# Attention of 64-wide heads: probabilities multiplied by inverse row sums on GpSimd, ahead of their transposes

## The diff under test

In 64-wide layers VectorE takes the reciprocals of the row sums of `s - 1` in step `s`, behind the maxima of `s` and ahead of the copy of the transposed probabilities. GpSimd multiplies the probabilities in place, in two instructions (one for each half of the queries, both heads). TensorE waits for both before it transposes. The spread sums, their transposes and the late multiplication are left out; ScalarE copies the value products straight to where the output projection reads them.

```diff
--- before.py
+++ after.py
@@ -46,6 +46,7 @@
         self.NC = self.inner // P
         self.CS = self.per // 2
         self.wide = dh == 16 and not normed
+        self.scaled = dh == 64
         self.G = heads // 2
         self.NS = 2 * self.G
         self.TB = P if selected else S
@@ -657,7 +658,15 @@
                             i = nc.gpsimd.tensor_tensor(v, v, bv, ALU.add)
                         i.then_inc(k.rexp_ready, 1)
                     return
-                for n in range(L.NS // L.CS):
+                for u in range(L.NS if L.scaled else 0):
+                    pool.wait_ge(k.rsum_ready, u + 1)
+                    for q in range(L.nt):
+                        keys = P * (q + 1) if masked else L.TB
+                        probs = k.Pb[:, u % 2, :, 0:keys].rearrange("p (j q) n -> p j q n", j=2)[:, :, q, :]
+                        each = k.rs[:, u, :].rearrange("p (j q) -> p j q", j=2)[:, :, q]
+                        nc.gpsimd.tensor_tensor(probs, probs, each.unsqueeze(2).to_broadcast([P, 2, keys]),
+                                                ALU.mult).then_inc(k.rexp_ready, 1)
+                for n in range(0 if L.scaled else L.NS // L.CS):
                     pool.wait_ge(k.rsum_ready, n + 1)
                     if n >= 2:
                         pool.wait_ge(k.r_ready, n - 1)
@@ -738,6 +747,11 @@
                     if 0 <= u < L.NS and u % L.CS == L.CS - 1:
                         n = u // L.CS
                         act.wait_ge(k.av_ready, u + 1)
+                        if L.scaled:
+                            a, c = divmod(n, L.NC)
+                            nc.scalar.activation(OT[:, c, a * L.TB:(a + 1) * L.TB], k.ps[:, 6, 0:L.TB],
+                                                 ACT.Copy).then_inc(k.o_copied, 1)
+                            continue
                         if n >= 2:
                             act.wait_ge(k.av_normed, n - 1)
                         nc.scalar.activation(k.ob[:, n % 2, 0:L.TB], k.ps[:, 6, 0:L.TB], ACT.Copy).then_inc(k.o_copied, 1)
@@ -823,7 +837,10 @@
                         copies(pe, N - 2)
                     if 0 <= u < L.NS:
                         for j in range(2):
-                            pe.wait_ge(k.probs_ready, L.E * u + (j + 1) * L.nt)
+                            if L.scaled:
+                                pe.wait_ge(k.rexp_ready, L.nt * (u + 1))
+                            else:
+                                pe.wait_ge(k.probs_ready, L.E * u + (j + 1) * L.nt)
                             if u >= 1:
                                 pe.wait_ge(k.pT_copied_a if j else k.pT_copied_v, u)
                             for kt, qt in tiles:
@@ -833,7 +850,10 @@
                             i.then_inc(k.pT_ready, 1)
                     for a in range(2):
                         if s == START[a]:
-                            pe.wait_ge(*used)
+                            if L.scaled:
+                                pe.wait_ge(k.o_copied, L.NC * (a + 1))
+                            if used:
+                                pe.wait_ge(*used)
                             for q in range(L.nt):
                                 for c in range(L.NC):
                                     o = a * L.TB + q * P
@@ -871,7 +891,7 @@
                                 i = nc.tensor.matmul(out, v, k.PT[:, u % 2, j, kt * L.TB:(kt + 1) * L.TB - q0],
                                                      start=start, stop=stop, skip_group_check=True)
                         i.then_inc(k.av_ready, 1)
-                        if last:
+                        if last and not L.scaled:
                             if used:
                                 pe.wait_ge(*used)
                             pe.wait_ge(k.rexp_ready, L.nt * (n + 1))
@@ -995,12 +1015,15 @@
                             nc.vector.tensor_reduce(k.nm[:, s, 2 * j:2 * j + L.nt], src, AX.X, ALU.max,
                                                     negate=True).then_inc(k.negmax_ready, 1)
                     u = s - 1
+                    if L.scaled and 0 <= u < L.NS:
+                        dve.wait_ge(k.probs_ready, L.E * (u + 1))
+                        nc.vector.reciprocal(k.rs[:, u, :], k.sums[:, u, :]).then_inc(k.rsum_ready, 1)
                     if 0 <= u < L.NS:
                         dve.wait_ge(k.pT_ready, 2 * u + 1)
                         if u >= 2:
                             dve.wait_ge(k.av_ready, u - 1)
                         nc.vector.tensor_copy(seen(k.PT[:, u % 2, 0, :]), seen(k.ps[:, 4, :])).then_inc(k.pT_copied_v, 1)
-                    if 0 <= u < L.NS and u % L.CS == L.CS - 1:
+                    if 0 <= u < L.NS and u % L.CS == L.CS - 1 and not L.scaled:
                         n = u // L.CS
                         dve.wait_ge(k.probs_ready, L.E * (u + 1))
                         rv, sm = (x[:, n * L.CS:(n + 1) * L.CS, :].rearrange("p s (j q) -> p (s j) q", j=2)[:, :, 0:L.nt]
```

## What the kernel has to compute

```python
q = (x @ Wq).reshape(b, sq, 16, 64).transpose(0, 2, 1, 3)
k = (context @ Wk).reshape(b, -1, 16, 64).transpose(0, 2, 1, 3)
v = (context @ Wv).reshape(b, -1, 16, 64).transpose(0, 2, 1, 3)
sim = jnp.einsum('bhid,bhjd->bhij', q, k) * 64 ** -0.5
attn = jax.nn.softmax(sim, axis=-1)
out = jnp.einsum('bhij,bhjd->bhid', attn, v)
return out.transpose(0, 2, 1, 3).reshape(b, sq, 1024) @ Wo + bo
```

## Baseline

| | before |
|---|---|
| time of one launch, median of three | 3962.49 us |
| the profiled execution: span | 3959.3 us |
| TensorE (PE) busy | 3480.0 us, 88% |
| TensorE weight loads (PEld) busy | 2445.6 us, 62% |
| VectorE (DVE) busy | 1860.7 us, 47% |
| ScalarE (ACT) busy | 1487.1 us, 38% |
| GpSimd (POOL) busy | 348.6 us, 9% |

### One profiled run, no edit

One profiled execution on the slowest core, in us unless ns is written; L12 is line 12 of the kernel. 1 busy time (PEld: TensorE's weight loads), 2 busy tenths in 40 slices (PEclk: granted clock), 3 DMA queues, 4 the chain that ended last, 5 costly groups with the idle time before them and its releaser, 6 DMA issues. The chain is left out here.

```text
span 3959.3 us, 50295 instructions
## 1 busy us (share of the span) xinstructions
PE 3480.0 (88%) x16860; PEld 2445.6 (62%) x16860; DVE 1860.7 (47%) x4553; ACT 1487.1 (38%) x4840; POOL 348.6 (9%) x734
## 2 busy tenths in 40 slices
PE   7999976888999996689999999989999999972994
PEld 6787654555566765568886667664566665651663
DVE  5655675444444545555554445515444553543001
ACT  4554533333334443345554434400234443430110
POOL 1000001000000100000000001000001100114003
PEclk9999987888999998899999999998999999995997
DMA  1000001000000000010000000040000000013112
GB/s 46 0 0 16 8 16 44 0 0 0 17 4 4 4 0 14 0 44 0 0 0 26 4 4 4 0 191 0 23 1 0 0 0 10 4 65 153 48 59 75
DMA packets 18573, 87.51 MB, mean 22 GB/s; under 512 B 2287, under 2 KB 10702, under 8 KB 15041
## 3 DMA queue, kind: packets, MB, share of 16 engines
q1 hardware_dynamic: 15424, 79.03, 5.3%
q0 software_dynamic: 3072, 7.50, 0.7%
HBM read 72.74 MB, written 14.68 MB: 22 GB/s over the span
## 5 line engine op out<-in xcount | busy, mean ns | idle before, releaser
L726 ACT ACTIVATE Pb<-ps,nm 128x256 f32<-128x256 f32 (+1 forms) x1664 | 726.8, 448 | 801.9 <-DVE nm L995 742.0
L815 PE MATMUL ps<-work 128*128 128x256 f32 (+1 forms) x3328 | 730.8, 356 | 0.9 <-ACT work L695 0.8
L995 DVE TENSOR_REDUCE nm<-ps 128x2 f32<-128x512 f32 (+1 forms) x896 | 548.6, 630 | 211.8 <-PE ps L815 206.7
L815 PEld LDWEIGHTS ps<-work 128*128 128x128 f32 x3328 | 563.0, 191 | 82.5 <-issue 8.7
L871 PE MATMUL ps<-PT,work 128*64 128x256 f32 (+4 forms) x3328 | 517.2, 363 | 2.0
L831 PE MATMUL ps<-ident,Pb 128*128 128x128 f32 x2944 | 409.9, 274 | 20.2 <-ACT PT L735 13.8
L871 PEld LDWEIGHTS ps<-PT,work 128*64 128x64 f32 (+2 forms) x3328 | 337.1, 155 | 101.2 <-issue 42.8
L831 PEld LDWEIGHTS ps<-ident,Pb 128*128 128x128 f32 x2944 | 347.5, 141 | 75.6 <-ACT Pb L726 25.5
L666 POOL COPY rexp<-rs 128x128 f32<-128x128 f32 x560 | 151.0, 298 | 2327.7 <-DVE rs L1008 2313.5
L778 PE MATMUL ps<-hT,arena 128*128 128x512 f32 (+1 forms) x576 | 276.8, 640 | 72.0 <-PEq L197 69.8
L726 ACT ACTIVATION_READ_ACCUMULATOR Pb<-ps,nm 128x1 f32 x1664 | 335.4, 202 | 0.0
(11 more groups left out here) (245 smaller groups left out, 3702.9 us busy)
## 6 DMA issues: line engine op xcount, KB each, us to landing
work<-moe SPq DMA_DIRECT2D x10, 2048.0 KB, 27.3
arena<-moe SPq DMA_DIRECT2D x6, 2048.0 KB, 14.4
arena<-w SPq DMA_DIRECT2D x2, 4224.0 KB, 13.2
cT<-ctxT SPq DMA_DIRECT2D x16, 384.0 KB, 3.4
arena<-w SPq DMA_DIRECT2D x1, 4096.0 KB, 13.5
xb<-work SPq DMA_DIRECT2D x2, 2048.0 KB, 9.1
Pb<-xb SPq DMA_DIRECT2D x8, 512.0 KB, 4.8
arena<-w SPq DMA_DIRECT2D x2, 1282.0 KB, 5.7
```

The lines of the kernel that those rows point to most:

```text
L726: nc.scalar.activation(k.Pb[:, s % 2, m, 0:keys], k.ps[:, 2 * (s % 2) + j, q * S:q * S + keys], ACT.Exp, bias=k.nm[:, s, m:m + 1], accum_o ...
L815: i = nc.tensor.matmul(bank[:, q * S:q * S + keys], k.QT[:, h, a * L.TB + q * P:a * L.TB + (q + 1) * P], KT[:, c, a * L.TB:a * L.TB + keys ...
L995: nc.vector.tensor_reduce(k.nm[:, s, 2 * j:2 * j + L.nt], src, AX.X, ALU.max, negate=True).then_inc(k.negmax_ready, 1)
```

## On the chip

Change in run time: +22.7%.

The changed kernel took 4863.19 us (median of four runs, 4857.07 to 4863.55) against 3961.72 us before, likewise the median of four runs: a ratio of 1.2272, 95% interval 1.2255 to 1.2289, so 901 us slower.

A forecast was written before the change was run, and what follows sets the result against it. The prediction took TensorE to set the pace in the 64-wide layers. To 3962 us before it added 750 us of waiting, net of the removed transposes, and 250 us of lost clock: about 4960 us, from 4660 to 5260.

The forecast's parts named there:

- the order on VectorE: 64-wide layers: reciprocal of step s-1 issued behind both maxima of step s, so TensorE waits after the scores.
- The size of the wait: TensorE ahead of the transposes: 3.6 us more per step, 3.0 in the causal layer, about 750 us in all.
- The largest mis-sized term: GpSimd ahead of the transposes: two added multiplications of 512 elements, 1.2 us each, 2.4 to 2.55 us for both.
- a starting point: TensorE's transposes in a steady step: start near 1448.0 instead of 1444.13, 3.9 us later.
- The clock: TensorE after pauses of 3.4 us per step: lower granted clock takes 0.3 to 1.7 us, likeliest 1.1, 250 us in all.
- The gain: TensorE in each step: two transposes of spread sums removed, about 0.26 us.
- The rival that was named: VectorE issues the reciprocal before the maxima, GpSimd hides behind the scores: 3904 us; chance of faster 0.01.

## Afterwards

### Why the prediction held in its mechanism, and which sizes were off

It forecast 4960 us, from 4660 to 5260, and 4863.19 was measured.

- **The main cause of the 901 us** was named ahead: the order on VectorE. The reciprocal of step `s - 1` is issued behind the maxima of step `s`, these wait for the scores of step `s`, and TensorE issues those right before the transposes of step `s - 1`, which now wait for GpSimd. With nothing but the reciprocal moved ahead of the maxima the kernel took 4080.81 us: 782 of the 901 us are gone, GpSimd doing the same work.
- **Two factors make the chain, and they do not add.** With the order kept and GpSimd's multiplication cut to two keys a row, the kernel took 4238.72 us, 624 us less; with both edits 3953.07 us, 910 less, not 624 + 782 = 1406. Behind the maxima every microsecond of GpSimd stops TensorE; ahead of them most of it is hidden behind TensorE's own work.
- **The size of the wait was too large.** About 750 us were forecast for TensorE's waiting, less the transposes left out: 3.6 us a step. With TensorE's pauses filled by transposes that nobody uses, so that the clock stayed at 1.00 in the steady steps, the kernel took 4637.76 us: 676 us above before, and 7.02 us a step against 3.99, so 3.03. The largest mis-sized term is GpSimd's: 2.4 to 2.55 us for two instructions, from an addition of 1024 elements in 2387 ns, with 2.5 put into the sum, where the trace of the changed kernel has 1039 ns for 512 elements with a broadcast factor, 2.04 us for both. Another 0.22 us is a starting point: the new start of the transposes was set against the start of their weight loads before, 1444.13 us, while they themselves started at 1444.35 (`1444.35 1.04 PE L831 MATMUL ps<-ident,Pb 128*128 128x128 f32 x8`); behind the pause both start together, at 2628.66. With the transposes left out worth 0.17 and not 0.26 us, 3.6 less 0.46 and 0.22 and plus 0.09 is 3.01. The Trainium skill, "GPSIMD Engine Reference", section 3.1, gives 4497 ns for an f32 addition of 2048 elements and puts its pace down to the two inputs; by that figure I estimate 2.2 ns an element. The additions of 1024 elements here, 2373 and 2387 ns, are on that scale; the multiplications of 512 by a broadcast factor, at 2.03 ns an element, lie below it, and here the trace decides.
- **The clock was forecast at 250 us**, and the measurements lie on both sides of that, in part by luck: it came from 1.1 us a step, for which no row was given. The filled kernel, at a mean granted clock of 0.939 as before the change against 0.881, took 225 us less (4863.19 less 4637.76), which is the low end, as it has some 20 us of other waits that the changed kernel has not; TensorE's busy time is 288 us longer than in the kernel with two keys a row (3763.4 against 3475.6 us), where as many instructions ran at a clock of 0.98 to 1.00 in the 64-wide layers. Idle for 2.98 us in each step, TensorE fell from a granted clock of 1.00 to 0.50, and eight transposes took 1.97 us instead of 1.10. The Trainium skill, "TensorE: Matmul & The Clock Gate", section "HAM oscillation — how this bites in real kernels", describes this: a loop that waits between short blocks of matmuls can start every block at the low clock. The trace agrees in part: of six blocks of transposes from 2620 to 2665 us, three took 1.97 us, and three (1.09 and 1.10 us) still ran at the full clock and lost it a little later.
- **The gain was over-valued.** The transposes of the spread inverse sums, which the change leaves out, were taken at 0.26 us a step, at the pace of other transposes. With GpSimd's work cut and the reciprocal moved, a step takes 3.82 us against 3.99, so they were worth 0.17; and of 38 us over 224 steps only 9 reached the end, as 32.9 us of waits for GpSimd remained. The rival that was named, a gain to 3904 us with the reciprocal early and GpSimd hidden, is thus not to be had by this move: with GpSimd's full work it gave 4080.81.

So of the 901 us, 225 to 288 are the clock, with 250 forecast, and 613 to 676 the waiting, with 750 forecast. The 97 us by which the forecast lay above the time are thus the wait's, within what these runs can tell apart. With only the reciprocal moved, 116.5 us of waits for GpSimd remain, and 32.9 with its multiplication cut to two keys as well. A quicker multiplication of all keys, or another stage in the pipeline, was not tried.

### What to carry to other kernels

When work moves to an idle engine, follow the issue order of every engine on its way: a new operation on VectorE that stands behind one that waits for the newest scores makes the old data wait for the new, whatever the idle engine's load is. Here the place of a 0.17 us reciprocal decided over 782 of 901 us, and GpSimd went from 9% busy to 14% while it stopped TensorE in all 224 steps. Where a pause of TensorE is unavoidable, read the granted clock beside it: here the waiting cost 613 to 676 us net, and the clock 225 to 288 us more.

### What was not expected of the hardware

GpSimd's multiplication by a broadcast factor took 612 ns for 256 elements, 1039 for 512 and about 0.2 us for 4: 1.67 ns an element between the first two. Additions of two whole tensors on the same engine (line 645) took 2387 ns for 1024 elements, more than twice the 1039 ns for half as many; what makes the difference, the broadcast factor or something else, was not tested.

TensorE's clock stayed at 1.00 with pauses of 1.30 us every 5.34 us (GpSimd's work cut to two keys), and with 1.02 us left every 7.02 us of a pause filled with unused transposes; with pauses of 2.98 us it fell in every one of the five steps looked at, but not at the same place of the step.
